# A four-layer graph network: the first layer's reorder moved from DRAM onto the chip, and softmax's scores prepared by block

### Which function is being tuned?

```python
# first layer: 32 relations, each a mix of 8 bases
weight = jnp.einsum('rb,bio->rio', w_comp, bases)
xw = jnp.einsum('ni,rio->nro', h, weight)
msg = xw[src, rel_type] * norm
out = relu(segment_sum(msg, dst))
# third layer: 8 heads
alpha = ...                                   # one score per edge and head
alpha = jnp.where(alpha >= 0, alpha, 0.2 * alpha)
amax = jax.ops.segment_max(alpha, dst, num_segments=n)
ex = jnp.exp(alpha - amax[dst])
denom = jax.ops.segment_sum(ex, dst, num_segments=n)
out = segment_sum(h_src * (ex / denom[dst])[..., None], dst)
```

### Which lines change?

In the first layer the DRAM tensor is gone. Each 512-column bank of `l_xb` is moved to `l_S` by two transfers (one per base) as soon as it is emptied, in turn with the quarters of the table's store. For this the columns of the turned window are written in another order, so that a base's rows go to every eighth partition. A semaphore per bank counts arrivals, and ScalarE waits for a bank's own transfers of the window before. In softmax the leaky ReLU is done block by block in place of the copy of the scores, a block's keys are one copy, and the breaks are found by block, three blocks behind.

```diff
-    xb_dram = nc.dram_tensor("xb_dram", (NW1 * P, BASES * D), F32).ap()
...
-        penalty = A[:, 0:NSC + 1]
-        prefix = A[:, NSC + 8:2 * NSC + 8]
+        penalty = A[:, NSC + 8:2 * NSC + 9]
+        prefix = A[:, 0:NSC]
...
-        l_xb_out = sem("l_xb_out")
-        l_s_in = [sem(f"l_s_in{u}") for u in range(3)]
+        l_s_in = [sem(f"l_s_in{b}") for b in range(XBANKS)]
...
+                def reorder_bank(k, n):
+                    sp.wait_ge(l_xb_free, XBANKS * k + n + 1)
+                    for b in (2 * n, 2 * n + 1):
+                        sp.dma_start(l_S[k % 3][b:P:BASES, :].rearrange("i (g o) -> i g o", o=D),
+                                     l_xb[:, b * D:(b + 1) * D]).then_inc(l_s_in[n], 16)
+
                 for k in range(NW1 + 2):
                     q = k - 2
-                    if q >= 0:
-                        store_quarter(q, 0)
-                        store_quarter(q, 1)
-                    if k < NW1:
-                        sp.wait_ge(l_xb_free, XBANKS * (k + 1))
-                        sp.dma_start(xb_rows[k], l_xb).then_inc(l_xb_out, 16)
-                    if q >= 0:
-                        store_quarter(q, 2)
-                    if k < NW1:
-                        sp.wait_ge(l_xb_out, 16 * (k + 1))
-                        if k >= 3:
-                            sp.wait_ge(l_full, TBANKS * (k - 2))
-                        for g in range(BASES):
-                            sp.dma_start(l_S[k % 3][:, g * D:(g + 1) * D],
-                                         xb_dram[k * P + g * 16:k * P + (g + 1) * 16, :].rearrange("i (b o) -> (i b) o", o=D)).then_inc(l_s_in[k % 3], 16)
-                    if q >= 0:
-                        store_quarter(q, 3)
+                    if 3 <= k < NW1:
+                        sp.wait_ge(l_full, TBANKS * (k - 2))
+                    for n in range(XBANKS):
+                        if k < NW1:
+                            if n == 0:
+                                reorder_bank(k, 0)
+                            if n < XBANKS - 1:
+                                reorder_bank(k, n + 1)
+                        if q >= 0:
+                            store_quarter(q, n)
...
-                    turned = ps[:, 0, 0:D].rearrange("p (c n) -> p c n", c=2)
+                    turned = ps[:, 0, 0:D].rearrange("p (c g i) -> p c i g", c=2, g=BASES)
+                    high_, low_ = (t[:, k % 2, :, :].rearrange("p c (i g) -> p c i g", g=BASES) for t in (xt_high, xt_low))
...
-                ch(dve.scalar_tensor_tensor(A[:, 0:NSC], A[:, 0:NSC], 0.2, A[:, 0:NSC], ALU.mult, ALU.max))
...
+                    dve.tensor_copy(key, dv[:, :, i * BLK:(i + 1) * BLK].unsqueeze(3).to_broadcast([P, QS, BLK, HEADS]))
                     for b in range(BLK):
-                        dve.tensor_copy(dst, av[:, :, i * BLK + b, :])
-                        ins = dve.tensor_copy(key, dv[:, :, i * BLK + b:i * BLK + b + 1].to_broadcast([P, QS, HEADS]))
+                        ins = dve.scalar_tensor_tensor(score[:, :, b, :], part_[:, :, b, :], 0.2, part_[:, :, b, :], ALU.mult, ALU.max)
                     ins.then_inc(m_copied, 1)
-                dve.wait_ge(m_evac, 2 * QB)
-                ch(dve.tensor_tensor(penalty[:, 1:NSC], keyT[:, 1:NSC], keyT[:, 0:NSC - 1], ALU.not_equal))
-                ch(dve.tensor_scalar(penalty[:, 1:NSC], penalty[:, 1:NSC], -BIG, None, ALU.mult))
-                ch(dve.tensor_reduce(col[:, 0:1], penalty[:, 1:NSC], AX.X, ALU.min))
+                def breaks(i):
+                    first, last_ = max(1, i * 512), (i + 1) * 512
+                    dve.wait_ge(m_evac, 2 * (i + 1))
+                    ch(dve.tensor_tensor(penalty[:, first:last_], keyT[:, first:last_], keyT[:, first - 1:last_ - 1], ALU.not_equal))
+                    ch(dve.tensor_scalar(penalty[:, first:last_], penalty[:, first:last_], -BIG, None, ALU.mult))
+                    ch(dve.tensor_reduce(lowest[:, i:i + 1], penalty[:, first:last_], AX.X, ALU.min))
+
+                for i in range(QB):
+                    columns(i)
+                    if i >= 3:
+                        breaks(i - 3)
+                for i in range(QB - 3, QB):
+                    breaks(i)
+                ch(dve.tensor_reduce(col[:, 0:1], lowest, AX.X, ALU.min))
...
-                    if b == 0 and k >= 1:
-                        act.wait_ge(l_xb_out, 16 * k)
+                    if k >= 1:
+                        act.wait_ge(l_s_in[b], 32 * k)
...
-                    act.wait_ge(l_s_in[m % 3], 16 * BASES * (m // 3 + 1))
+                    for b in range(XBANKS):
+                        act.wait_ge(l_s_in[b], 32 * (m + 1))
```

More of the change, by code:

```diff
@@ L345, in layer0_transfers @@
             def layer0_transfers(_):
-                xb_rows = xb_dram.rearrange("(w p) c -> w p c", p=P)
                 rows = table.rearrange("(w p) c -> w p c", p=P)
@@ L759, in turned_halves @@
                     dve.wait_ge(l_turned, k + 1)
-                    dve.tensor_copy(xt_high[:, k % 2, :, :], turned).then_inc(l_xt_high, 1)
+                    dve.tensor_copy(high_, turned).then_inc(l_xt_high, 1)
                     dve.wait_ge(l_xt_high, k + 1)
-                    dve.tensor_tensor(xt_low[:, k % 2, :, :], turned, xt_high[:, k % 2, :, :].bitcast(F32), ALU.subtract).then_inc(l_xt_ready, 1)
+                    dve.tensor_tensor(low_, turned, high_.bitcast(F32), ALU.subtract).then_inc(l_xt_ready, 1)
                 def low_rows(m):
@@ L998, in softmax, with columns @@
             def softmax(_):
-                ch(dve.scalar_tensor_tensor(A[:, 0:NSC], A[:, 0:NSC], 0.2, A[:, 0:NSC], ALU.mult, ALU.max))
                 av = A[:, 0:NSC].rearrange("p (q m h) -> p q m h", q=QS, h=HEADS)
                 dv = dloc[:, 0:KP].rearrange("p (q m) -> p q m", q=QS)
-                for i in range(QB):
+                lowest = small[:, 0:QB]
+                def columns(i):
                     u = i % 2
@@ L1005, in softmax @@
                         dve.wait_ge(m_turned, i - 1)
+                    score, key = (work[:, u * 1024 + n * 512:u * 1024 + (n + 1) * 512].rearrange("p (b q h) -> p q b h", b=BLK, h=HEADS) for n in range(2))
+                    part_ = av[:, :, i * BLK:(i + 1) * BLK, :]
+                    dve.tensor_copy(key, dv[:, :, i * BLK:(i + 1) * BLK].unsqueeze(3).to_broadcast([P, QS, BLK, HEADS]))
                     for b in range(BLK):
-                        dst = work[:, u * 1024 + b * P:u * 1024 + (b + 1) * P].rearrange("p (q h) -> p q h", h=HEADS)
-                        key = work[:, u * 1024 + 512 + b * P:u * 1024 + 512 + (b + 1) * P].rearrange("p (q h) -> p q h", h=HEADS)
-                        dve.tensor_copy(dst, av[:, :, i * BLK + b, :])
-                        ins = dve.tensor_copy(key, dv[:, :, i * BLK + b:i * BLK + b + 1].to_broadcast([P, QS, HEADS]))
+                        ins = dve.scalar_tensor_tensor(score[:, :, b, :], part_[:, :, b, :], 0.2, part_[:, :, b, :], ALU.mult, ALU.max)
                     ins.then_inc(m_copied, 1)
-                dve.wait_ge(m_evac, 2 * QB)
-                ch(dve.tensor_tensor(penalty[:, 1:NSC], keyT[:, 1:NSC], keyT[:, 0:NSC - 1], ALU.not_equal))
-                ch(dve.tensor_scalar(penalty[:, 1:NSC], penalty[:, 1:NSC], -BIG, None, ALU.mult))
-                ch(dve.tensor_reduce(col[:, 0:1], penalty[:, 1:NSC], AX.X, ALU.min))
+                def breaks(i):
[11 more added lines that the diff above has]
+                ch(dve.tensor_reduce(col[:, 0:1], lowest, AX.X, ALU.min))
                 ch(dve.tensor_copy(col[:, 1:2], keyT[:, 0:1]))
```

### Where does the old version spend its time?

One profiled execution on the slowest core, in us unless ns is written; L12 is line 12 of the kernel. 1 busy time (PEld: TensorE's weight loads), 2 busy tenths in 40 slices (PEclk: granted clock), 3 DMA queues, 4 the chain that ended last, 5 costly groups with the idle time before them and its releaser, 6 DMA issues.

```text
span 6488.5 us, 77567 instructions
## 1 busy us (share of the span) xinstructions
PE 4984.0 (77%) x19175; PEld 3378.6 (52%) x19176; DVE 3934.8 (61%) x9442; ACT 1587.9 (24%) x3091; POOL 3604.0 (56%) x3549
## 2 busy tenths in 40 slices
PE   4777759999997777777566666449999997676776
PEld 3454537777775433434344444337878875333333
DVE  5444456666655666665666666776666665555555
ACT  2444434444442000000222222213333331000000
POOL 0000017777775777777777777423333334777776
PEclk8888869999998777777888888769999998666666
DMA  6999985666664444444777777446677774344343
GB/s 229 378 368 375 371 320 196 218 215 216 215 214 161 124 124 123 124 123 119 233 244 241 243 244 244 145 136 229 235 246 236 237 235 154 115 117 117 116 117 110
DMA packets 483436, 1330.95 MB, mean 205 GB/s; under 512 B 138722, under 2 KB 263500, under 8 KB 413317
## 3 DMA queue, kind: packets, MB, share of 16 engines
q1 hardware_dynamic: 322613, 883.66, 38.0%
q0 software_dynamic: 160464, 443.17, 23.7%
HBM read 688.06 MB, written 638.42 MB: 204 GB/s over the span
## 4 chain that ended last, share of the span: by engine, by line
PE 57%; DMA 12%; DVE 11%; issue 10%; POOL 5%; SPq 2%; ACT 1%; DVEq 1%; POOLq 0%; ACTq 0%
PE ps L1411 27%; PE ps L1586 10%; PE ps L1435 8%; DMA xb_dram<-W 7%; PE ps L1569 5%; PE ps L1371 3%; DMA work<-place_dram 3%; POOL ring L634 2%; POOL A L634 2%; DVE W L819 2%; DVE A L819 2%; SPq L480 1%; PE ps L1386 1%; DMA A<-gat_table,ix 1%; DVEq L785 1%
## 5 line engine op out<-in xcount | busy, mean ns | idle before, releaser
L622 POOL DMA_INDIRECT ring<-table,idx x2490 | 2370.6, 952 | 1761.4 <-DVEq L843 898.6
L1411 PE MATMUL ps<-ring,W 128*128 128x256 f32 x3320 | 1197.4, 480 | 432.5 <-DVE W L819 275.2
L1411 PEld LDWEIGHTS ps<-ring,W 128*128 128x128 f32 x3320 | 688.2, 230 | 862.9 <-DVE W L819 398.2
L819 DVE TENSOR_SCALAR W<-iota,dloc,norm 128x128 f32<-128x128 f32 x1660 | 599.4, 362 | 770.4 <-PE ps L1411 759.0
L1411 PE MATMUL ps<-ring,A 128*128 128x256 f32 x1660 | 715.7, 539 | 272.1 <-DVE A L819 205.3
L647 POOL TENSOR_TENSOR ring<-ring,work 128x1024 f32<-128x1024 f32 x208 | 406.3, 1955 | 807.2 <-DMA ring<-rows_dram 806.9
L1586 PE MATMUL ps<-W_r,work_r 128*128 128x512 f32 x1960 | 701.1, 440 | 0.0
L837 DVE TENSOR_TENSOR X<-X,ps 128x256 f32 x1660 | 685.4, 413 | 14.9 <-PE ps L1411 12.7
L1411 PEld LDWEIGHTS ps<-ring,A 128*128 128x128 f32 x1660 | 342.2, 248 | 612.0 <-DVE A L819 369.9
L1435 PE MATMUL ps<-W_r,work_r 128*128 128x512 f32 x1568 | 560.5, 440 | 0.0
L1151 DVE TENSOR_TENSOR X<-X,ps 128x264 f32 x830 | 351.9, 424 | 331.9 <-PE ps L1569 273.0
(11 more groups left out here) (239 smaller groups left out, 6943.0 us busy)
## 6 DMA issues: line engine op xcount, KB each, us to landing
table<-A SPq DMA_DIRECT2D x294, 1024.0 KB, 6.5
ring<-rows_dram SPq DMA_DIRECT2D x208, 528.0 KB, 4.6
table<-A SPq DMA_DIRECT2D x49, 1280.0 KB, 5.5
table<-W SPq DMA_DIRECT2D x49, 1280.0 KB, 7.0
rows_dram<-ring SPq DMA_DIRECT2D x52, 1056.0 KB, 4.6
rows_dram<-A SPq DMA_DIRECT2D x52, 1056.0 KB, 4.6
xb_dram<-W SPq DMA_DIRECT2D x49, 1024.0 KB, 8.8
ring<-table,idx POOLq DMA_INDIRECT x2490, 2.8
```

The source lines that it names most:

```text
L622: pool.indirect_dma_start(out=f_ring[:, s % NR, :], out_offset=None, in_=src, in_offset=bass.IndirectOffsetOnAxis(ap=idx[:, s:s + 1], axis ...
L819: return dve.tensor_scalar(marks_[:, k % G, :], iota[:, :], dloc[:, k:k + 1], norm[:, k:k + 1], ALU.is_equal, ALU.mult).then_inc(wk.onehot ...
L1411: pe.matmul(ps[:, s % banks, 0:D], marks_[:, s % G, :], f_ring[:, s % NR, :], start=True, stop=True).then_inc(wk.step_done, 1)
```

### How long did it take before?

| | |
|---|---|
| median of three runs | 6486.24 us (6486.07 to 6493.02) |
| the profiled execution's own time | 6490.32 us |
| its span | 6488.5 us |
| TensorE busy | 4984.0 us (77%) |
| VectorE busy | 3934.8 us (61%) |
| ScalarE busy | 1587.9 us (24%) |
| GpSimd busy | 3604.0 us (56%) |
| DMA, mean rate | 205 GB/s, 1330.95 MB |
| store to `xb_dram`, share of the chain that ended last | 7% |

### What was expected?

The prediction took the DMA engines to bound the first layer and VectorE softmax. It forecast 130 us less from 49 windows and 2 us less in softmax, and expected 6,356 us, between 6,320 and 6,420.

### Faster or slower?

The edit saved 1.9% of the run time.

| | before | after |
|---|---|---|
| median | 6486.97 us (8 runs) | 6367.83 us (6357.95 to 6371.02, 8 runs) |
| the profiled execution's span | 6488.5 us | 6362.6 us |
| TensorE busy | 4984.0 us (77%) | 4957.0 us (78%) |
| VectorE busy | 3934.8 us (61%) | 3941.9 us (62%) |
| DMA bytes | 1330.95 MB | 1279.57 MB |

The ratio is 0.9812, with a 95% interval of 0.9801 to 0.9823: faster by 119 us, inside the range given.

The account below looks back on a forecast made before the run.

Parts of the forecast that it names:

- the range given: Whole kernel: the forecast time of 6,356 us was to lie between 6,320 and 6,420 us.
- The forecast of 14.4 us a window: First layer: a window falls from 17.07 to 14.4 us, a little above the 14.25 left for the DMA.
- 51 MB less at 373 GB/s is 2.81 us a window: First layer: one 1,024 KB pass per window dropped over 49 windows, 138 us in all at the DMA's mean rate.
- The wait for the whole store goes: First layer: ScalarE may empty each bank once its own transfer of the window before has landed; no separate size.
- The next bound is near: TensorE's 13.3 us: First layer: TensorE, busy 156.09 of 200 us, needs 13.3 us a window, against 14.25 left for the DMA.
- will not overlap perfectly: First layer: DMA and TensorE work overlap imperfectly, so 14.4 us a window was taken instead of 14.25.
- 2 us less: Softmax, bound by VectorE: saved copies, mostly eaten by fixed costs of finding the breaks in thirteen pieces, win 2 us.
- The strongest way to no gain: First layer: 1 KB tile-to-tile pieces cost as much as store plus load; about 6,485 us; chance of within 0.2%: 0.04.
- the first layer's 130 us: First layer: 49 windows, each 2.65 us shorter, make 130 us less.

### Why was the prediction right?

**The main cause.** The change is faster because it takes work off the DMA engines, which bound the first layer. A window of the layer went from 16.9 to 14.5 us, and the layer ended 120.9 us sooner, against 119 us measured for the whole kernel. With the first layer's part alone the kernel took 6361.4 us. With all the DRAM bytes kept and ScalarE's wait for the store removed it took 6468.0 us, with the engines 98.8% busy at 16.5 us a window. What bounded the layer was read rightly from the 95% DMA share. A busy engine here is one with a packet under way; whether the engine or the memory at either end sets a packet's time was not tried.

**The forecast of 14.4 us a window** came out at 14.5, but by errors that largely cancel, so its closeness is luck. It started from 17.07 us, a count of 41 stores in 700 us; the distance between the stores gives 16.9. The step "51 MB less at 373 GB/s is 2.81 us a window" priced the bytes at the mean rate. Before, the engines were busy 0.952 x 16.9 = 16.1 us of a window; after, all of 14.5: 1.6 us were taken off them, not 2.81. With the reorder left out a window keeps them busy 10.2 us. So the store and the read-back had cost 5.9 us for 2 MB, and the transfers from tile to tile cost 4.3 us for 1 MB: more per byte, not the same. The packets say why: the store's 8 KB rows cost 2.5 us per MB and the read-back's 1 KB pieces 3.4, and the change kept 1 KB pieces (3.8 us) and dropped the cheaper pass. The other error made up for most of it: the forecast took the 5% in which the engines had stood idle as staying, and they filled. That gave 0.8 us a window. Together a window gave 2.4 us, against 2.65 forecast.

**"The wait for the whole store goes"** was right, and by itself worth little. With ScalarE made to wait for all of the window's transfers again, on the chip, the kernel took 6386.4 us, 19 more, and a window 0.3 us more. With the DRAM traffic kept and that wait gone, a window took 16.5 us, 0.4 less than before. The chain of waits before was full of the store to DRAM; the landing it waited for was mostly the visible end of a full DMA queue.

**"The next bound is near: TensorE's 13.3 us"** was wrong. It read TensorE's busy time at the clock of that stretch, granted at 0.87. With the reorder left out a window took 12.1 us, TensorE was busy 374.1 us for 33 windows, 11.3 us each, and the clock was granted at 1.00. Busy time at a reduced clock is not a floor. That TensorE comes next fits that kernel, where it was busy 187 of 200 us; its price was too high. It did no harm here, since the DMA stayed the bound, at 100% and not a little below it as "will not overlap perfectly" had it.

**Softmax "2 us less"** was wrong in sign: the stretch up to the first scan grew from 48.7 to 52.7 us. The step counted VectorE's own instructions and left out who else was working. GpSimd clears the accumulators for 10.88 us from the moment softmax starts. Before, VectorE's first instruction was the leaky ReLU, which ran its 7.09 us beside it, and only the first copy after it was held:

```profile
4153.44 7.09 DVE L999 SCALAR_TENSOR_TENSOR A<-A 128x6656 f32<-128x6656 f32 x1 [1.30 <-SPq L303]
4153.47 10.88 POOL L640 MEMSET X<- 128x12936 f32 x1 [6.71 <-SPq L303]
4160.57 3.86 DVE L1009 COPY work<-A 128x128 f32<-128x128 f32 x1
```

After, the first instruction is a copy, and it stands for the whole clearing, while the next one takes 0.41 us:

```profile
4025.15 11.18 DVE L1006 COPY work<-dloc 128x512 f32<-128x512 f32 x1 [1.28 <-SPq L301]
4025.18 10.88 POOL L636 MEMSET X<- 128x12936 f32 x1 [6.76 <-SPq L301]
...
4037.06 0.41 DVE L1006 COPY work<-dloc 128x512 f32<-128x512 f32 x1
```

In both, the held copy ends as the clearing ends (4164.4 and 4036.3 us). With the clearing held back to the first scan, the copy took 0.43 us, the stretch 41.7 us, and the kernel 6355.3 us. So the new order cost 11.0 us of standing behind the clearing. The old one had cost some 3.6 us (the first copy's 3.86 us against 0.21 us for a later one); without it, an estimate from these two rows, the old stretch would have been 45.1 us. The softmax part is thus worth about 3.4 us of work on VectorE, near the 2 forecast, and gave back 7.4 by what it put first. The Trainium skill ("SBUF — State Buffer", section "SBUF: two separate sides") says that GpSimd and VectorE share one pair of ports as an exclusive lock. VectorE takes it in its two-port modes, or with two SBUF inputs against a GpSimd operation that reads SBUF. The traces agree: the copy was held 11.18 us, while the two-input leaky ReLU went on beside a clearing, which reads nothing, and the two-input scan took 14.03 us beside it and 14.02 us without. In which mode the held copy ran, no trace shows.

**The strongest way to no gain**, that the 1 KB pieces cost as much as store and load together, was partly true: 4.3 us a window against 5.9.

**The sum.** The 6,356 us are the time before less the first layer's 130 us; the 2 us forecast for softmax are not in them. The time came 12 us above. The first layer gave 120.9 us instead of 130, since a window gave 2.4 us and not 2.65, and softmax cost 4. By the profiles the unchanged parts gave 9 us back (7.4 and 1.6), for which nothing here shows a cause; the median after lies 3.4 us above the profiled execution.

### What carries over to other kernels?

When the DMA engines are the bound, as at 95% busy here, count a transfer by the engine time it takes, not by its bytes at the mean rate: here 1 MB stored to DRAM in 8 KB rows took 2.5 us of the engines, and 1 MB in 1 KB pieces 3.4 us from DRAM and 3.8 us between tiles. Measure a loop's period between the same event many turns apart, not by a count in a fixed stretch: that put this window 1% too long. A long wait on a transfer in the chain may only be the visible end of a full queue; removing that wait and keeping the bytes gave a sixth of the gain here. Before putting a plain copy first in a phase, look at what GpSimd does in that moment.

### What did the runs show of the hardware?

The granted TensorE clock of the first layer differed between these kernels. From 200 to 700 us it was 0.86 before, where TensorE waited up to 5.1 us for another engine, and 0.89 after (up to 2.4 us); from 200 to 600 us with the reorder left out it was 1.00 (up to 0.5 us). The longest pause does not order the kernels, though: with ScalarE made to wait for all of a window's transfers on the chip, the clock was 0.92 with pauses up to 3.6 us. What sets the share is open. Two products of the kernel before, one without a pause and one straight after a pause (idle before it in brackets):

```profile
516.58 1.66 PE L1371 MATMUL ps<-W_r,work_r 128*128 128x512 f32 x6
...
530.12 2.93 PE L1371 MATMUL ps<-W_r,work_r 128*128 128x512 f32 x6 [4.05 <-ACT W L1184]
```

The same six matmuls take 1.66 us where the granted clock reads 1.00 (its level of 2.4 GHz; 516.5 to 518.3 us) and 2.93 us where it reads 0.50 (1.2 GHz; 529.9 to 533.1 us), 1.77 times as long. TensorE's busy time per window fell from 13.1 us before to 13.0 after and 11.3 without the reorder, for the same matmuls.

Transfers in 1 KB pieces cost the DMA engines more per MB than 8 KB rows: 3.4 us read from DRAM and 3.8 us from tile to tile, against 2.5 us for rows stored to DRAM. The median 1 KB packet took 46 ns in both uses, so eight of them 368 ns against 309 ns for the median 8 KB row. The rest lies in packets that took longer: from tile to tile a tenth of them took 93 ns or more. Whether the spread over every eighth partition makes these was not tried. The Trainium skill ("DMA: Bandwidth & Descriptors", section "Why small descriptors are slow (HBM only)") says that transfers from SBUF to SBUF don't suffer the penalty of small pieces. Here a 1 KB piece from tile to tile took no less time than one from DRAM (46 ns in the median of both, 59 against 53 in the mean) and more per byte than an 8 KB row, and the measurement decides.
